# Routed rows summed in DRAM by accumulating indirect stores, in a mixture-of-experts block

## The chip, the cores and the metric

The kernel runs on one core of a Trainium2 chip. The metric is the device time of one execution in microseconds (us), lower is better. The kernel before was timed in three runs.

## The reference, cut to what matters

A gated cross-attention block is followed by a gated mixture-of-experts block. There are 4 x 1024 = 4096 tokens with 256 features each. The second half, which is where the change lies, computes:

```python
scores = sigmoid(x @ router_w)                         # 16 experts
_, top_idx = top_k(scores + expert_bias, 2)            # two experts per token
shared_out = silu(x @ sw1) * (x @ sw2) @ sw3           # hidden width 1024
routed = sum over the token's 2 experts of  (silu(x @ w1[e]) * (x @ w2[e]) @ w3[e]) * gate[e]
out = x_after_attention + tanh(g_ffn) * (shared_out + routed)      # x in the products is the layer norm of x
```

Everything is in 32-bit floats. The factor tanh(g_ffn) of the routed part is inside the gates that the kernel keeps.

## The kernel before, in words

All tokens are cut into 8 chunks of 512 (NCH = 8), a chunk into 4 tiles of 128 tokens. The kernel has two blocks.

**First block.** It runs attention and, behind it by one chunk, the layer norm and the router. It leaves three things in DRAM: the normalised rows (`xn2_rows`), their transpose (`xn2T_cols`), and cleared slots. A slot is a row of `slots_x`; each expert owns whole tiles of 128 slots, 80 tiles in all (TILES). `slot_home` holds for each slot one integer: the row of `y_rows` to which its result goes; an empty slot points at a row of its own behind the 8192 real ones. In SBUF stay `x_sb` (the residual), `hot` and `gate`.

**Second block, shared stage.** TensorE runs the shared expert on 8 chunks, each product in three passes of split operands (lines 1492 to 1494). `h_done` counts the 8 hidden tiles of each chunk. VectorE adds each finished chunk into `x_sb` (line 1400) and counts it in `y_added`. Meanwhile GpSimd places the tokens (`place`, lines 1188 to 1204): for each tile of 128 tokens and each of its two experts one indirect store of the rows and one of the homes. SyncE's queue feeds both: in a loop over pairs of chunks it waits for `h_done`, loads `xT`, waits for `rows_placed`, loads the next rows. The rows stand in the SBUF of the first two experts' weights (EARLY = 2), so these weights are loaded last (line 1127), when the last rows are placed.

**Hand-over.** When `h_done` is complete and all of w12 is loaded, ScalarE makes the high parts of the 16 experts' weights (line 1274), VectorE and GpSimd the low parts (lines 1411 and 1229). VectorE adds the last chunk to `x_sb` as its second piece of work there. TensorE starts the routed stage when all low parts are ready.

**Routed stage.** 80 tiles, software-pipelined. For a tile TensorE turns the input (1542), runs the up products of the tile's expert (1492 to 1494), turns the hidden rows (1558) and runs the down product (1565). VectorE does four pieces for each tile: `low_xs` (1418), `hidden` (1423), `turn_hidden` (1428), `outputs` (1437). `outputs(t)` copies the bank to `ys[t % 2]` after the store of tile t-2 has landed. GpSimd runs `store_tile(t)`: it waits until the store of tile t-2 has landed (`ys_stored[i]`, the semaphore of its own buffer), copies the tile's column of homes to `tile_home` (1217), waits for `ys_ready` and issues the indirect store (1221). So up to two stores are in flight.

**Last stage.** When all 80 stores have landed, SyncE loads `y_rows` chunk by chunk, twice 512 KB for each (1148), four chunks ahead. VectorE does 64 multiply-adds with the gate into `x_sb` (1475). SyncE stores each chunk to the output (1153).

Of the kernel before, what the change touches and what calls it, by code (L numbers as in the profile page):

```python
# [13 lines left out]
P = 128  # L14
# [67 lines left out]
def flamingo_block(nc, x, ctx_in, g_xattn, g_ffn, wq, bq, wk, bk, wv, bv, wo, bo,  # L82
# [20 lines left out]
    x_t = x.rearrange("b (n p) d -> p (b n) d", p=P)  # L103
    out_t = out.rearrange("b (n p) d -> p (b n) d", p=P)
# [28 lines left out]
    slot_home = nc.dram_tensor("slot_home", [TILES * P, 1], I32, kind="Internal").ap()  # L133
# [11 lines left out]

    x_sb = sbuf("x_sb", [P, NT, D])

# [19 lines left out]
    with ExitStack() as st:  # L167
# [58 lines left out]
        no_home = sb("no_home", [P, TILES], I32)  # L226
# [5 lines left out]
        gated = sb("gated", [P, 4, TOPK, E])  # L232
# [44 lines left out]
        IDENT, CONSTS = 2, 13  # L277
# [24 lines left out]
        with nc.Block() as block:  # L302
            @block.sync
            def _(sp):
# [11 lines left out]
                sp.dma_start(x_sb[:, 0:2 * CHUNK_TILES, :], x_t[:, 0:2 * CHUNK_TILES, :]).then_inc(x_loaded, 16)  # L316
# [38 lines left out]
                def step(sp, q, b, k, early, front, back, prev):  # L355
# [49 lines left out]
                    if isinstance(q, int) and q == -2:  # L405
                        for pair in range(1, B):
                            sp.dma_start(x_sb[:, 2 * pair * CHUNK_TILES:2 * (pair + 1) * CHUNK_TILES, :],
                                         x_t[:, 2 * pair * CHUNK_TILES:2 * (pair + 1) * CHUNK_TILES, :]
                                         ).then_inc(x_rest_loaded, 16)
                    if isinstance(q, int) and q == 0:  # L410

                        for u, w in enumerate((sw1, sw2)):
                            sp.dma_start(s12[:, :, u, :], w[0].rearrange("(c p) n -> p c n", p=P)
                                         ).then_inc(shared_w_loaded, 16)
                        sp.dma_start(s3, sw3[0].rearrange("(c p) n -> p c n", p=P)).then_inc(shared_w_loaded, 16)
                        sp.dma_start(slot_home.rearrange("(p t) o -> p (t o)", p=P), no_home[:]
                                     ).then_inc(slots_cleared, 16)
# [11 lines left out]
                sp.wait_ge(slots_cleared, 16 * (NCH + 1))  # L429

            @block.gpsimd
            def _(pool):
# [19 lines left out]
                const(g.iota(no_home[:], pattern=[[1, TILES]], base=TOPK * T, channel_multiplier=TILES))  # L452
# [120 lines left out]
            def _(dve):  # L573
# [45 lines left out]
                def route_step(r, u):  # L619
# [30 lines left out]
                    if u == 8:  # L650
                        last = v.tensor_tensor(gated[:], hot[:, t], score[:].rearrange(
                            "p t (o e) -> p t o e", o=1).to_broadcast([P, 4, TOPK, E]), ALU.mult)
# [297 lines left out]
    with ExitStack() as st:  # L950
# [3 lines left out]
        def ps(name):  # L954
            return st.enter_context(nc.psum_tensor(name, [P, CH], F32))

        AHEAD = 4
# [5 lines left out]


        y_rows = nc.dram_tensor("y_rows", [TOPK * T + TILES * P, D], F32, kind="Internal").ap()
# [32 lines left out]
        home = sb("home", [P, NT, TOPK], I32)  # L998
# [26 lines left out]
        home_now = [sb(f"home_now{i}", [P, CHUNK_TILES, TOPK], I32) for i in range(2)]  # L1025
        homes = sb("homes", [P, TILES], I32)
# [4 lines left out]
                for i in range(2)]  # L1031

# [26 lines left out]
        got = [sem(f"got{i}") for i in range(AHEAD)]  # L1059
        got_used = sem("got_used")  # L1060
# [4 lines left out]

        assert TOPK * NT * D <= E * KC * 2 * RH
        outs_in = w12[:].rearrange("p e c n -> p (e c n)")[:, 0:TOPK * NT * D].rearrange(
            "p (t k d) -> p t k d", k=TOPK, d=D)
# [18 lines left out]
        with nc.Block() as block:  # L1087
            @block.sync
            def _(sp):
# [24 lines left out]
                with sp.Fori(1, NCH // 2) as j:  # L1114
                    for i in range(2):

                        sp.wait_ge(h_done, HT * (j * 2 + i - 1))
                        sp.dma_start(xT[i][:], xn2T_cols[:, :, bass.ds((j * 2 + i) * CH, CH)]
                                     ).then_inc(xT_loaded[i], 16)
                    for i in range(2):  # L1120

                        sp.wait_ge(rows_placed[i], j * N_SCATTER)
                        sp.dma_start(rows[i], xn2_rows[:, bass.ds((j * 2 + i) * CHUNK_TILES, CHUNK_TILES), :]
                                     ).then_inc(rows_loaded[i], 16)
# [13 lines left out]
                sp.dma_start(homes[:], slot_home.rearrange("(t p) o -> p (t o)", p=P), allow_slow_non_contiguous=True  # L1138
# [7 lines left out]
                def load_outputs(c, i):  # L1146
                    for k in range(TOPK):
                        sp.dma_start(outs_in[:, chunk_tiles(c), k, :], y_rows[bass.ds(c * CH + k * T, CH), :].rearrange(  # L1148
                            "(t p) d -> p t d", p=P)).then_inc(got[i], 16)

                def store_out(c):
                    sp.wait_ge(got_used, c + 1)
                    sp.dma_start(out_t[:, chunk_tiles(c), :], x_sb[:, chunk_tiles(c), :]).then_inc(out_stored, 16)

                for i in range(AHEAD):
                    load_outputs(i, i)
                with sp.Fori(0, NCH // AHEAD - 1) as j:
                    for i in range(AHEAD):
                        store_out(j * AHEAD + i)
                        load_outputs(j * AHEAD + AHEAD + i, i)  # L1160
                for c in range(NCH - AHEAD, NCH):
                    store_out(c)
# [3 lines left out]
            def _(pool):  # L1166
# [10 lines left out]
                const(g.iota(home[:], pattern=[[P, NT], [T, TOPK]], base=0, channel_multiplier=1))  # L1177
# [10 lines left out]
                def place(c, i, j):  # L1188


                    after(pool, rows_placed[i], j * N_SCATTER)
                    pool.sem_inc(pool_holds, 1)
                    g.tensor_copy(idx[i][:], slot[:, chunk_tiles(c), :]).then_inc(idx_ready, 1)
                    g.tensor_copy(home_now[i][:], home[:, chunk_tiles(c), :]).then_inc(idx_ready, 1)
                    pool.wait_ge(idx_ready, 2 * c + 2)
                    pool.wait_ge(rows_loaded[i], j * 16 + 16)
                    pool.sem_inc(pool_holds, 1)
                    for t in range(CHUNK_TILES):
                        for k in range(TOPK):
                            at_slot = bass.IndirectOffsetOnAxis(ap=idx[i][:, t, k:k + 1], axis=0)  # L1200
                            pool.indirect_dma_start(out=x_rows, out_offset=at_slot, in_=rows[i][:, t, :],  # L1201
                                                    in_offset=None).then_inc(rows_placed[i], 16)
                            pool.indirect_dma_start(out=slot_home, out_offset=at_slot, in_=home_now[i][:, t, k:k + 1],  # L1203
                                                    in_offset=None).then_inc(rows_placed[i], 16)
# [19 lines left out]

# [6 lines left out]
                pool.wait_ge(homes_loaded, 16)  # L1231
                store_tile(0, 0)
# [70 lines left out]
            def _(dve):  # L1303
# [127 lines left out]
                def outputs(t, i):  # L1431
                    dve.wait_ge(down_done, t + 1)
                    if isinstance(t, int) and t < 2:
                        pass
# [30 lines left out]


                with dve.Fori(0, NCH // AHEAD) as j:
                    for i in range(AHEAD):
                        c = j * AHEAD + i
                        dve.wait_ge(got[i], j * (16 * TOPK) + 16 * TOPK)  # L1470
                        for k in range(TOPK):
                            for t in range(CHUNK_TILES):
                                tile = bass.ds(c * CHUNK_TILES + t, 1)
                                row = x_sb[:, tile, :].rearrange("p o d -> p (o d)")
                                last = v.scalar_tensor_tensor(row, outs_in[:, tile, k, :].rearrange("p o d -> p (o d)"),  # L1475
                                                              gate[:, tile, k], row, ALU.mult, ALU.add)
                            if k == 0:
                                last.then_inc(y_added, 1)
                                dve.wait_ge(y_added, NCH + c + 1)
                        last.then_inc(got_used, 1)  # L1480
# [156 lines left out]
```

## Time and profile before

| what | us |
|---|---|
| median of 3 timed runs | 977.5 (976.18 to 977.52) |
| span of the profiled execution, first to last instruction | 1076.1 |
| shared stage (about 403 to 790 us of the span) | 387 |
| hand-over, low parts of the weights (790 to 816) | 26 |
| routed stage (816 to 1034) | 218 |
| last stage (1037 to 1076) | 39 |

The profiled execution has no time recorded beside its span, and the span is 98.6 us longer than the median of the timed runs. Durations read from the trace are those of the profiled execution. The stages follow each other almost without overlap on TensorE, so each can be read by what bounds it alone.

### The profile page before, as it was taken

How to read it: one execution, taken by the hardware profiler on the slowest of the kernel's cores; microseconds unless marked ns; L12 is line 12 of the kernel's file. 1: busy time of each engine (PE TensorE's matmuls, PEld its weight loads, DVE VectorE, ACT ScalarE, POOL GpSimd, SP SyncE). 2: the span in 40 equal slices, each digit the busy share in tenths (PEclk: the TensorE clock that was granted, in tenths of full speed). 3: DMA queues.
4: the chain of work that ended last, by engine and by line, in shares of the span. 5: the costliest groups of instructions: out<-in, count | busy, mean ns of one | idle time of the engine just before them, and what ended most of it. 6: DMA issues, size and time to landing. Idle time of an engine off the chain costs nothing.

```text
span 1076.1 us, 15461 instructions
## 1 busy us (share of the span) xinstructions
PE 847.1 (79%) x4180; PEld 639.4 (59%) x4181; DVE 543.3 (50%) x1333; ACT 321.8 (30%) x608; POOL 283.4 (26%) x357
## 2 busy tenths in 40 slices
PE   5469889889889848839659938988947999999930
PEld 4136556556555536728548817866836888888820
DVE  3376657758758464504214302422375555555537
ACT  2015435445444533203113202312361222222200
POOL 3010101101101100560730370055061444444420
PEclk9868989999989978959769957998888999999975
DMA  7782853553552419621100210021161323333359
GB/s 134 187 225 59 235 142 103 133 139 106 132 141 89 139 40 331 118 79 59 54 25 19 83 49 24 0 98 39 51 90 50 98 97 97 97 97 97 97 165 333
DMA packets 123665, 117.09 MB, mean 109 GB/s; under 512 B 47855, under 2 KB 105319, under 8 KB 123623
## 3 DMA queue, kind: packets, MB, share of 16 engines
q1 hardware_dynamic: 114663, 97.67, 33.3%
q0 software_dynamic: 8960, 18.92, 5.2%
q8 instruction: 18, 0.29, 0.1%
q14 instruction: 24, 0.20, 0.1%
HBM read 57.06 MB, written 45.95 MB: 96 GB/s over the span
## 4 chain that ended last, share of the span: by engine, by line
PE 46%; issue 8%; DVE 4%; DMA 2%; SPq 1%; ACT 1%; DVEq 0%; POOL 0%; POOLq 0%; ACTq 0%
PE bank L1492 12%; PE bank L1493 12%; PE bank L1494 12%; PE bank L1565 6%; DVE w_lo L1411 2%; PE bank L1542 2%; PE bank L1558 2%; DMA w<-y_rows 1%; DVE x_sb L1400 1%; DVE x_sb L1475 1%; DMA y_rows<-ys,tile_home 0%; SPq L1148 0%; DMA xT<-xn2T_cols 0%; DVEq L1475 0%; ACT act_s L1260 0%
## 5 line engine op out<-in xcount | busy, mean ns | idle before, releaser
L1373 DVE TENSOR_TENSOR act_s<-act_s,bank 128x512 f32<-128x512 f32 x64 | 44.0, 687 | 203.5 <-ACT act_s L1260 156.7
L742 DVE TENSOR_REDUCE mx<-S 128x2 f32<-128x320 f32 x256 | 110.2, 481 | 26.2 <-PE S L905 26.1
L1221 POOL DMA_INDIRECT y_rows<-ys,tile_home x80 | 79.0, 987 | 133.7 <-DMA y_rows<-ys,tile_home 98.7
L1492 PE MATMUL bank<-xT_hi,s_hi 128*128 128x512 f32 x256 | 106.1, 414 | 9.9 <-issue 8.8
L1493 PE MATMUL bank<-xT_lo,s_hi 128*128 128x512 f32 x256 | 105.8, 413 | 9.8 <-issue 9.8
L1494 PE MATMUL bank<-xT_hi,s_lo 128*128 128x512 f32 x256 | 105.0, 410 | 7.5 <-issue 7.4
L558 ACT ACTIVATE probs<-S 128x512 f32<-128x512 f32 x160 | 91.9, 602 | 56.0 <-PE S L916 46.0
L1260 ACT ACTIVATE act_s<-bank 128x512 f32<-128x512 f32 x64 | 38.2, 598 | 231.8 <-remote 131.4
L1201 POOL DMA_INDIRECT slots_x<-w,idx x64 | 62.9, 982 | 162.2 <-DMA w<-xn_rows 140.8
L905 PE MATMUL S<-k_max,q_st 96*128 96x320 f32 x256 | 77.4, 368 | 24.8 <-DMA k_max<-stacks 18.8
L1492 PE MATMUL bank<-s_hi,act_hi 128*128 128x256 f32 x256 | 75.8, 296 | 25.7 <-issue 23.5
L1492 PE MATMUL bank<-w_hi,xsT_hi 128*128 x160 | 70.5, 441 | 20.5 <-DVE xsT_lo L1418 20.5
L1493 PE MATMUL bank<-s_lo,act_hi 128*128 128x256 f32 x256 | 75.5, 295 | 13.6 <-issue 13.6
L1494 PE MATMUL bank<-s_hi,act_lo 128*128 128x256 f32 x256 | 75.5, 295 | 13.0 <-issue 13.0
L1565 PE MATMUL bank<-w,hidT 128*128 x320 | 82.4, 380 | 0.4 <-DVE ys L1437 0.4
L905 PEld LDWEIGHTS S<-k_max,q_st 96*128 96x128 f32 x256 | 49.9, 203 | 50.7 <-issue 26.3
L916 PE MATMUL S<-q_st,k_st 98*128 98x512 f32 x128 | 67.1, 539 | 11.6 <-DMA q_st<-mT 10.8
L1423 DVE TENSOR_TENSOR hid<-hid,bank 128x256 f32<-128x256 f32 x80 | 33.7, 421 | 81.5 <-ACT hid L1285 75.3
L1492 PEld LDWEIGHTS bank<-s_hi,act_hi 128*128 128x128 f32 x256 | 51.8, 202 | 34.3 <-issue 32.0
L1203 POOL DMA_INDIRECT slot_home<-home_now,idx x64 | 62.5, 977 | 25.5 <-issue 25.5
L1376 DVE TENSOR_TENSOR act_lo<-act_s,act_hi 128x512 fp32r<-128x512 f32 x64 | 44.5, 695 | 43.9 <-ACT act_hi L1262 38.5
L1494 PEld LDWEIGHTS bank<-xT_hi,s_lo 128*128 128x128 f32 x256 | 51.2, 200 | 23.7 <-issue 12.6
(161 smaller groups left out, 1628.3 us busy)
## 6 DMA issues: line engine op xcount, KB each, us to landing
slots_x<-zeros SPq DMA_DIRECT2D x8, 1280.0 KB, 5.5
xs<-slots_x SPq DMA_DIRECT2D x80, 128.0 KB
q_st<-qh SPq DMA_DIRECT2D x128, 64.0 KB, 2.5
w<-y_rows SPq DMA_DIRECT2D x16, 512.0 KB, 8.2
w<-in_L_ffn_routed_w_dram SPq DMA_DIRECT2D x4, 1792.0 KB, 16.6
x_sb<-in_x_dram SPq DMA_DIRECT2D x4, 1024.0 KB, 7.8
q_st<-ql SPq DMA_DIRECT2D x64, 64.0 KB, 2.0
xn_rows<-xn2c SPq DMA_DIRECT2D x8, 512.0 KB, 2.7
```

Of the source, the lines that this page charges most:

```text
L558: s.activation(probs[:, g % 2, i, :], S[banks[kind, u]][:], ACT.Exp, scale=SCALE).then_inc(probs_ready, 1)
L742: v.reduce_max(mx[:, t, :, p], S[banks[kind, u]][:, 0:2 * KP].rearrange("p (k i) -> p i k", i=2), AX).then_inc(sa_read, 1)
L905: mm(bank[:, 0:2 * KP], q_st[1 - k][0:ROWS, p, t * P:(t + 1) * P], k_max[:, p, :], start=True, stop=True).then_inc(sa_done, 1)
L916: last = mm(bank[:], k_st[:, p, 3 * HALF + i % 2:3 * HALF + i % 2 + 2 * P - 1:2], q_st[k][:, p, :], start=True, stop=True)
L1201: pool.indirect_dma_start(out=x_rows, out_offset=at_slot, in_=rows[i][:, t, :], in_offset=None).then_inc(rows_placed[i], 16)
L1203: pool.indirect_dma_start(out=slot_home, out_offset=at_slot, in_=home_now[i][:, t, k:k + 1], in_offset=None).then_inc(rows_placed[i], 16)
L1221: pool.indirect_dma_start(out=y_rows, out_offset=bass.IndirectOffsetOnAxis(ap=tile_home[i][:], axis=0), in_=ys[i][:], in_offset=None).then ...
L1376: v.tensor_tensor(act_lo[m % 4][:], act_s[m % 4][:], act_hi[m % 4][:].bitcast(F32), ALU.subtract).then_inc(act_ready, 1)
L1492: mm(out_, lhs_hi, rhs_hi, start=start, stop=False)
L1493: mm(out_, lhs_hi, rhs_lo, start=False, stop=False)
L1494: return mm(out_, lhs_lo, rhs_hi, start=False, stop=stop)
L1565: last = mm(bank[6 + i][:, 0:D], hidT[i][:, r, :], w3[:, bass.ds(e, 1), r, :].rearrange("p o n -> p (o n)"), start=r == 0, stop=r == NR - 1)
```

## The change

- `y_rows` (two rows per token) is replaced by `sums` in DRAM, one row per token plus one for each slot. Both homes of a token are now the same row: its own.
- A slot's home becomes a pair: the row and, as a float, the gate. Placing therefore stores 8 bytes for each slot instead of 4 (same count of stores), and GpSimd makes one small copy more for each chunk. `homes` is loaded with both words.
- The tokens of a chunk are laid out as (partition, tile) instead of (tile, partition), so that a partition's four rows are 4 KB in one piece, in the load of x and in every store and copy of a chunk.
- `outputs` multiplies by the gate of the slot instead of copying.
- Each chunk of `x_sb` (residual and shared part) is stored in `sums` by SyncE (`store_base`) during the shared stage. Chunks 0 to 4 follow a later chunk's xT load, chunks 5 and 6 stand behind the loop with a wait for `h_done` of their own, ahead of the load of the first two experts' weights, and chunk 7 behind the late w3 load.
- `store_tile` adds into `sums` (`compute_op=ALU.add`), and it waits until the store of the tile just before it has landed, as two adds to the same row may not be in flight together.
- The last stage becomes 8 copies of 512 KB from `sums` to the output, DRAM to DRAM, issued one after the other.

```diff
+                def store_base(c):
+                    sp.wait_ge(y_added, c + 1)
+                    sp.dma_start(sums_t[:, c], x_chunks[:, c]).then_inc(base_stored, 16)
+
+                for j in range(1, NCH // 2):
                     for i in range(2):
+                        c = j * 2 + i
+                        sp.wait_ge(h_done, HT * (c - 1))
+                        sp.dma_start(xT[i][:], xn2T_cols[:, :, c * CH:(c + 1) * CH]).then_inc(xT_loaded[i], 16)
+                        if c >= 3:
+                            store_base(c - 3)
...
+                for c in range(NCH - 3, NCH - 1):
+                    sp.wait_ge(h_done, HT * (c + 2))
+                    store_base(c)
                 for i in range(2):
                     sp.wait_ge(rows_placed[i], NCH // 2 * N_SCATTER)
                 load_w12(slice(0, EARLY))
...
                 sp.wait_ge(h_done, NCH * HT)
                 load_w3(slice(LATE, E))
-                sp.dma_start(homes[:], slot_home.rearrange("(t p) o -> p (t o)", p=P), allow_slow_non_contiguous=True
+                store_base(NCH - 1)
+                sp.dma_start(homes[:], slot_home.rearrange("(t p) o -> p t o", p=P), allow_slow_non_contiguous=True
                              ).then_inc(homes_loaded, 16)
                 run_tiles(sp, 2, TILES, load_tile)
...
-                for i in range(AHEAD):
-                    load_outputs(i, i)
-                with sp.Fori(0, NCH // AHEAD - 1) as j:
...
+                for c in range(NCH):
+                    rows_ = slice(c * CH, (c + 1) * CH)
+                    sp.dma_start(out_rows[rows_, :].rearrange("(p t) d -> p t d", p=P),
+                                 sums[rows_, :].rearrange("(p t) d -> p t d", p=P)).then_inc(out_stored, 16)
...
                 def store_tile(t, i):
 
-                    if not isinstance(t, int) or t >= 2:
-                        pool.wait_ge(ys_stored[i], (t - i) * 8)
-                        pool.sem_inc(pool_holds, 1)
-                    g.tensor_copy(tile_home[i][:], homes[:, bass.ds(t, 1)]).then_inc(home_ready, 1)
+                    g.tensor_copy(tile_home[i][:], homes[:, bass.ds(t, 1), 0]).then_inc(home_ready, 1)
                     pool.wait_ge(home_ready, t + 1)
                     pool.wait_ge(ys_ready, t + 1)
+                    if not isinstance(t, int) or t >= 1:
+                        pool.wait_ge(ys_stored[1 - i], (t + i) * 8)
                     pool.sem_inc(pool_holds, 1)
                     pool.indirect_dma_start(
-                        out=y_rows, out_offset=bass.IndirectOffsetOnAxis(ap=tile_home[i][:], axis=0),
-                        in_=ys[i][:], in_offset=None).then_inc(ys_stored[i], 16)
+                        out=sums, out_offset=bass.IndirectOffsetOnAxis(ap=tile_home[i][:], axis=0),
+                        in_=ys[i][:], in_offset=None, compute_op=ALU.add).then_inc(ys_stored[i], 16)
...
                 pool.wait_ge(homes_loaded, 16)
+                pool.wait_ge(base_stored, 16 * NCH)
...
-                    v.tensor_copy(ys[i][:], bank[6 + i][:, 0:D]).then_inc(ys_ready, 1)
+                    v.tensor_scalar(ys[i][:], bank[6 + i][:, 0:D], gates_in[:, bass.ds(t, 1), 1], None, ALU.mult
+                                    ).then_inc(ys_ready, 1)
...
-                with dve.Fori(0, NCH // AHEAD) as j:
-                    for i in range(AHEAD):
-                        c = j * AHEAD + i
-                        dve.wait_ge(got[i], j * (16 * TOPK) + 16 * TOPK)
...
```

## Rows read from the trace of the kernel before

**Rows 1.** The page's first line: length of the profiled execution and its instructions.
```profile
span 1076.1 us, 15461 instructions
```

**Rows 2.** Engines by stretch: from:to, length, busy us (count), PE clock, DMA share, GB/s.
```profile
790.00:816.00 26.00, 3.74 (x17) 2.89 (x16) 23.11 (x17) 14.07 (x17) 16.35 (x6) 0.62 0.54 69
816.00:1034.00 218.00, 215.56 (x1112) 177.83 (x1110) 123.69 (x318) 59.86 (x158) 93.24 (x158) 1.00 0.29 93
1034.00:1076.00 42.00, 0.00 (x0) 0.00 (x0) 26.40 (x64) 0.00 (x0) 0.99 (x1) 0.52 0.91 305
```

**Rows 3.** The indirect store of the routed stage, line 1221: durations in ns, starts, landing.
```profile
L1221 POOL DMA_INDIRECT y_rows<-ys,tile_home x80: 984/987/1002, 822.6 to 1034.4; - x80
...
DMA to landing us min/median/max: 2.4/2.4/2.7
```

**Rows 4.** Timeline in mid routed stage: start, length, engine, line, [idle before <- releaser].
```profile
862.40 0.42 DVE L1437 COPY ys<-bank 128x256 f32<-128x256 f32 x1
...
863.61 0.99 POOL L1221 DMA_INDIRECT y_rows<-ys,tile_home  x1 [1.40 <-DMA y_rows<-ys,tile_home]
...
873.26 0.41 DVE L1437 COPY ys<-bank 128x256 f32<-128x256 f32 x1
...
874.45 0.99 POOL L1221 DMA_INDIRECT y_rows<-ys,tile_home  x1 [1.49 <-DVE ys L1437]
```

**Rows 5.** Timeline at the end of the routed stage, same columns.
```profile
1030.38 0.99 POOL L1221 DMA_INDIRECT y_rows<-ys,tile_home  x1 [1.28 <-DMA y_rows<-ys,tile_home]
...
1031.37 0.19 POOL L1217 COPY tile_home<-homes 128x1 int32 x1
1032.38 0.98 POOL L1221 DMA_INDIRECT y_rows<-ys,tile_home  x1 [0.82 <-POOL tile_home L1217]
1032.89 0.42 DVE L1437 COPY ys<-bank 128x256 f32<-128x256 f32 x1 [1.47 <-DMA y_rows<-ys,tile_home]
...
1036.87 7.58 SPq L1148 DMA_DIRECT2D w<-y_rows  x8
```

**Rows 6.** The chain that ended last, its piece for the last store: start, length.
```profile
1034.38 2.43 DMA y_rows<-ys,tile_home
```

**Rows 7.** DMA issues: out<-in, engine, count, KB each, median us from issue to landing.
```profile
xn2T_cols<-xn2T SPq DMA_DIRECT2D x8, 512.0 KB, 3.2
xT<-xn2T_cols SPq DMA_DIRECT2D x8, 512.0 KB, 4.0
w<-xn_rows SPq DMA_DIRECT2D x8, 512.0 KB, 4.5
...
w<-in_L_ffn_routed_w_dram SPq DMA_DIRECT2D x4, 256.0 KB, 3.7
k_st<-stacks SPq DMA_DIRECT2D x4, 192.0 KB, 3.0
...
homes<-slot_home SPq DMA_DIRECT2D x1, 40.0 KB, 13.9
```

**Rows 8.** DMA issues, the store of the normalised rows, same columns.
```profile
xn_rows<-xn2c SPq DMA_DIRECT2D x8, 512.0 KB, 2.7
```

**Rows 9.** Timeline around the hand-over from the shared to the routed stage.
```profile
758.44 1.98 SPq L1099 DMA_DIRECT2D w<-in_L_ffn_routed_w_dram  x4
...
786.41 1.00 SPq L1105 DMA_DIRECT2D w<-in_L_ffn_routed_w_dram  x2
...
788.29 15.25 ACT L1274 CAST w_hi<-w 128x1024 fp32r<-128x1024 f32 x16
...
790.89 1.66 DVE L1400 SCALAR_TENSOR_TENSOR x_sb<-bank,tg,x_sb 128x256 f32<-128x256 f32 x4 [0.30 <-PE bank L1494]
```

**Rows 10.** Timeline of GpSimd while it places tokens, two stores back to back.
```profile
706.87 0.96 POOL L1203 DMA_INDIRECT slot_home<-home_now,idx  x1 [0.30 <-issue]
```

**Rows 11.** Attention stage, PE alone, by stretch: busy us, clock, DMA share, GB/s.
```profile
147.00:154.00 7.00, 4.46 (x29) 1.00 0.88 190
154.00:161.00 7.00, 4.77 (x12) 0.56 0.50 92
```

More of the change, by code:

```diff
@@ L101, in flamingo_block @@
     assert SQ == 2 * CH and D == 2 * P and P < SK <= P + QUAD and HD == 16 and H == 16
-    x_t = x.rearrange("b (n p) d -> p (b n) d", p=P)
-    out_t = out.rearrange("b (n p) d -> p (b n) d", p=P)
+    x_t = x.rearrange("b (c p t) d -> p (b c) t d", p=P, t=CHUNK_TILES)
     keep = ExitStack()
@@ L231, in flamingo_block @@
         best_f = sb("best_f", [P, 4, TOPK])
-        gated = sb("gated", [P, 4, TOPK, E])
+        gated = over("no_home", 0, "gated", [P, 4, TOPK, E])
+        homes_cleared = sem("homes_cleared")
         T0, T1, M, PV = ps("T0"), ps("T1"), ps("M"), ps("PV")
@@ L451, in _ @@
                 const(g.memset(minus_half[:], -0.5))
-                const(g.iota(no_home[:], pattern=[[1, TILES]], base=TOPK * T, channel_multiplier=TILES))
+                const(g.memset(no_home[:].bitcast(F32), 0.0))
+                const(g.iota(no_home[:, :, 0], pattern=[[1, TILES]], base=T, channel_multiplier=TILES))
                 const(g.iota(iota_e[:], pattern=[[1, E]], base=0, channel_multiplier=0,
@@ L1024, in flamingo_block @@
         idx = [sb(f"idx{i}", [P, CHUNK_TILES, TOPK], I32) for i in range(2)]
-        home_now = [sb(f"home_now{i}", [P, CHUNK_TILES, TOPK], I32) for i in range(2)]
-        homes = sb("homes", [P, TILES], I32)
+        home_now = [sb(f"home_now{i}", [P, CHUNK_TILES, TOPK, 2], I32) for i in range(2)]
+        homes = sb("homes", [P, TILES, 2], I32)
         tile_home = [sb(f"tile_home{i}", [P, 1], I32) for i in range(2)]
@@ L1031, in flamingo_block @@
                 for i in range(2)]
+        gates_in = homes[:].bitcast(F32)
+        sums_t = sums[0:T, :].rearrange("(c p t) d -> p c t d", p=P, t=CHUNK_TILES)
+        out_rows = out.rearrange("b q d -> (b q) d")
         bank = [ps(f"bank{i}") for i in range(8)]
@@ L1058, in flamingo_block @@
         ys_stored = [sem(f"ys_stored{i}") for i in range(2)]
-        got = [sem(f"got{i}") for i in range(AHEAD)]
-        got_used = sem("got_used")
+        base_stored = sem("base_stored")
         out_stored = sem("out_stored")
@@ L1113, in _ @@
                 load_w3(slice(0, LATE))
[L1114 removed]
+                def store_base(c):
+                    sp.wait_ge(y_added, c + 1)
+                    sp.dma_start(sums_t[:, c], x_chunks[:, c]).then_inc(base_stored, 16)
+                for j in range(1, NCH // 2):
                     for i in range(2):
[L1117 to L1119 removed]
+                        c = j * 2 + i
[3 more added lines that the diff above has]
+                            store_base(c - 3)
                     for i in range(2):
                         sp.wait_ge(rows_placed[i], j * N_SCATTER)
[L1123 to L1124 removed]
+                        sp.dma_start(rows[i], xn2_rows[:, chunk_tiles(j * 2 + i), :]).then_inc(rows_loaded[i], 16)
+                for c in range(NCH - 3, NCH - 1):
+                    sp.wait_ge(h_done, HT * (c + 2))
+                    store_base(c)
                 for i in range(2):
@@ L1176, in _ @@
                 fl = dict(allow_small_or_imprecise_dtypes=True)
-                const(g.iota(home[:], pattern=[[P, NT], [T, TOPK]], base=0, channel_multiplier=1))
+                const(g.iota(home[:].rearrange("p (c t) -> p c t", t=CHUNK_TILES),
+                             pattern=[[CH, NCH], [1, CHUNK_TILES]], base=0, channel_multiplier=CHUNK_TILES))
                 const(g.iota(iota_p[:], pattern=[[P, MAX_TILES]], base=0, channel_multiplier=0, **fl))
@@ L1193, in place @@
                     g.tensor_copy(idx[i][:], slot[:, chunk_tiles(c), :]).then_inc(idx_ready, 1)
-                    g.tensor_copy(home_now[i][:], home[:, chunk_tiles(c), :]).then_inc(idx_ready, 1)
-                    pool.wait_ge(idx_ready, 2 * c + 2)
+                    g.tensor_copy(home_now[i][:, :, :, 0], home[:, chunk_tiles(c)].rearrange(
+                        "p (t o) -> p t o", o=1).to_broadcast([P, CHUNK_TILES, TOPK])).then_inc(idx_ready, 1)
+                    g.tensor_copy(home_now[i][:, :, :, 1].bitcast(F32), gate[:, chunk_tiles(c), :]).then_inc(idx_ready, 1)
+                    pool.wait_ge(idx_ready, 3 * c + 3)
                     pool.wait_ge(rows_loaded[i], j * 16 + 16)
@@ L1202, in place @@
                                                     in_offset=None).then_inc(rows_placed[i], 16)
-                            pool.indirect_dma_start(out=slot_home, out_offset=at_slot, in_=home_now[i][:, t, k:k + 1],
+                            pool.indirect_dma_start(out=slot_home, out_offset=at_slot, in_=home_now[i][:, t, k, :],
                                                     in_offset=None).then_inc(rows_placed[i], 16)
@@ L1464, in _ @@
                 outputs(TILES - 1, 1)
-                with dve.Fori(0, NCH // AHEAD) as j:
-                    for i in range(AHEAD):
-                        c = j * AHEAD + i
-                        dve.wait_ge(got[i], j * (16 * TOPK) + 16 * TOPK)
[L1471 to L1480, printed above, removed]
             @block.tensor
```

42 lines of the change are left out of this document (15 added, 27 removed).

## The prediction, made before the changed kernel ran

> **What bounds the kernel now.** I read the trace in this order: length of the execution, engines by stretch, the indirect store by its line, the timeline of a few tiles, the end of the routed stage with the chain that ended last, and last the hand-over, because the change moves loads past it.
>
> The execution takes 1076.1 us [rows 1]. In the routed stage TensorE is busy 215.6 of 218 us at full clock, so TensorE is the bound there, and the DMA engines are at 0.29 [rows 2]. In the last stage TensorE does nothing, the DMA share is 0.91 at 305 GB/s, and VectorE's 26.4 us lie within the transfers: that stage is bound by transfers [rows 2].
>
> The stores set the question. The 80 start between 822.63 and 1034.38 us, which is 79 periods of 211.75/79 = 2.68 us [rows 3, 6]. Each holds GpSimd for 0.99 us and lands 2.4 us after its start [rows 3]; the chain gives 2.43 for the last one [rows 6]. That the count is from the start of the instruction can be seen twice. VectorE's last `outputs` waits for the store of 1030.38 and starts at 1032.89; SyncE's first load starts at 1036.87, 2.49 after the last store's start [rows 5, 6].
>
> The second number is what GpSimd needs from a released wait to the start of a store. `ys` is ready at 862.82 and the store starts at 863.61; it is ready at 873.67 and the store starts at 874.45: 0.79 and 0.78 us [rows 4]. After the copy of `tile_home` it is 0.82 [rows 5]. Two stores with no wait between them are only 0.30 apart [rows 10]. The trace names a landed store as what released most of these stores, but its waits are for the store two tiles back, which has long landed, and the constant 0.8 us behind `ys` says that VectorE's output did it. Before the change two stores overlap, so 2.43 + 0.8 costs nothing.
>
> **The change, part by part.** Let L be the time from a store's start to its landing and o the time from a released wait to the next store's start.
>
> *The new wait.* Store t+1 now starts only after store t has landed, and the landing is the last of its three conditions whenever L + o is above the 2.68 us of TensorE. The period of the routed stage becomes P = L + o. Behind the waiting store on GpSimd stands only the next `tile_home` copy. VectorE's `outputs(t)` waits for the landing of store t-2, which is the moment at which store t-1 is about to start; its 0.42 us are over long before store t-1 lands, and `low_xs`, `hidden` and `turn_hidden` behind it fit in the same gap. TensorE, two tiles ahead, waits for these. So the loop is GpSimd and the DMA alone, and TensorE idles for P - 2.68 in each tile.
>
> *o.* From below 0.30, the gap with no wait; from above 0.82. A wait, a semaphore increment and the store follow each other exactly as they do behind `ys` today, so I take 0.8 [rows 4, 5, 10].
>
> *L.* No accumulating store is in the trace. From below it is the plain store, 2.43. From above it is the plain store with a whole load from DRAM ahead of it, 192 KB in 3.0 us: 5.4 [rows 6, 7]. In between, the store must also fetch its old rows from DRAM. For the same 512 KB tensors a store takes 2.7 and a load 4.5 us, and 3.2 against 4.0 [rows 7, 8]. Reading from DRAM is thus 1.8 or 0.8 us longer than writing from SBUF, 1.3 on average. I take L = 2.43 + 1.3 = 3.7 and P = 4.5 us. Twice the read descriptors may also lengthen the 0.99 us on GpSimd; that is inside the upper bound.
>
> The routed stage: 79 x (4.5 - 2.68) = +143.8 us, and the last landing 3.7 - 2.43 = +1.3.
>
> The Trainium skill ("DMA: Bandwidth & Descriptors", section on latency and other measured facts) puts an access to HBM at 0.2 us on average and 2 us at high load. By the 0.2 the sum would be that of the first rival below; by the 2 us it would be 79 x 0.7 = 55 us more than mine. No row here shows such an access by itself.
>
> *The gate multiply.* It takes the place of a copy of the same tile, 0.42 us [rows 4], and VectorE is busy 123.7 of 218 us [rows 2]. It is hidden by the idle half of VectorE. Without that cover it would cost its own excess over 0.42, at most some 0.1 us a tile.
>
> *The last stage.* Before: 1076.1 - 1036.8 = 39.3 us for 8.4 MB of loads and 4.2 MB of stores, 320 GB/s, and all 64 multiply-adds. After: one copy of 4.2 MB. From below it runs at 320 GB/s: 13 us, and some 2.4 for the last landing, 15. From above each byte costs a load and a store, 8.4 MB at 320 GB/s: 26, and 2.4, 29. A copied byte passes the DMA engines once, as a loaded one does, so I take a value nearer to the lower end, 20: a gain of 19.3 us. SyncE's 8 issues are hidden behind the transfers.
>
> The same page of the Trainium skill (the row on HBM row pitch) has copies between HBM tensors at 207 to 214 GB/s for rows that don't collide. By that the stage would take 4.2/0.21 = 20, and 2.4 for the landing. No row here has a copy from DRAM to DRAM.
>
> *Base stores.* Eight stores of 512 KB, 2.7 us each to land [rows 8], hide behind the shared stage's TensorE work as far as chunks 0 to 4 go: `y_added` is long past when they are issued, so SyncE is held only for the issue. But chunk 6 waits for `h_done` to be complete, and the weights of the first two experts now stand behind it. Before they were issued at 758.44, 28 us early [rows 9]. Now they go out at 786.4 plus 0.5 for the base store, take 1.98 us to issue and 3.7 to land [rows 7, 9], and share the engines with 0.5 MB of base: about 792.5. ScalarE, which began at 788.29 [rows 9], needs them all. So the high and low parts and the first routed tile shift by +4.2 us; the range of this is 3 to 7. With them shifts VectorE's addition of chunk 7, from 790.9 to 795 [rows 9]; its base store lands near 800. The load of homes, 13.9 us [rows 7], is now issued after that addition, near 797 instead of 787.5, and lands near 811 to 813. The first store needs it at 826.8, so it is covered by some 14 us of weight splitting and first tiles; with no cover it would cost up to 9.
>
> *Placing.* One copy of 0.2 us more for each chunk on an engine that is idle most of the shared stage, 8 bytes in place of 4 for the same number of descriptors: 0. The x load in 4 KB pieces: at most 1 or 2 us at the start, taken as 0.
>
> **Sum.** 4.2 + 143.8 + 1.3 - 19.3 = +130.0 us. The profiled execution would go from 1076.1 to about 1206. Its span is 98.6 us above the median of the timed runs. TensorE in the routed stage is at full clock and 99% busy, so that surplus is not there, and I add the difference unscaled: 977.5 + 130 = 1107.5. If all of the trace were stretched alike, 130 would be 118.
>
> **Rivals.**
> 1. *The read is nearly free* (L = 2.63, P = 3.43): 4.2 + 59.3 + 0.2 - 19.3 = +44, 1022 us. For it speaks that a tile's 128 KB are small beside the 512 KB of my pairs of rows. Against it: even the 192 KB load takes 3.0 us.
> 2. *The store costs two whole transfers* (L = 5.4, P = 6.2): 4.2 + 278 + 3 - 19.3 = +266, 1243 us. Rows of 1 KB, each of them read, added and written, may pass one by one.
> 3. *TensorE's clock falls.* With P = 4.5 TensorE is busy 60% of the time. One stretch of attention with 4.46 of 7 us busy has the clock at 1.00, the next with 4.77 busy at 0.56 [rows 11]. At 1.2 GHz a tile would take 2 x 2.68 = 5.4 us, and if it stayed there TensorE would be the bound: 79 x 0.9 = +71 on top, 1178 us. At 99% busy the clock is at 1.00 [rows 2], and a slower TensorE would be that busy, so I expect this in parts only.
> 4. *Not slower.* The serial order is hidden if P stays under 2.68 + (39.3 - T - 4.2)/79, with T the last stage. For T = 15 that is 2.93. It takes L = 2.43 and o at 0.30: P = 2.73, 4.2 + 4.0 - 24.3 = -16, 961 us. The place is the gap between a landing and the next store's start. Against it stand three rows with 0.8.
>
> **How the numbers follow.** Forecast (L between 3.0 and 4.6) 0.50; rival 1 (L under 3.0) 0.20; rival 2 (L above 4.6) 0.18; rival 3 0.07; rival 4 0.05. The predicted time is the forecast's, 1107 us. The range goes down into rival 1 as far as its own centre, 1020, and up into rival 2 to L = 4.85, 1200, which leaves out 2 in 10. No change can be told below 0.2%, 2 us: faster 0.05 (rival 4), same 0.01, slower 0.94.
>
> **What the profile after would show.** Stores on line 1226 or near it spaced by P, each released by the landing of the one before, and o near 0.8 behind that landing. Their landing time is L. TensorE's busy share in the routed stage near 0.6, its idle time ended by VectorE. ScalarE's first high part near 792 to 793. The last stage near 20 us, DMA alone. The prediction is wrong in its size by 79 us for each us by which L + o is off 4.5, and wrong in its sign only if stores follow each other in under 2.93 us.

## The result, and the profile after

The changed kernel takes 1106.9 us (median of 4 runs, 1103.6 to 1110.5) against 976.8 us for the kernel before (4 runs, 971.5 to 977.5). The ratio is 1.133, 95% interval 1.129 to 1.137: slower by 13.3%. The kernel before took 976.8, 969.1, 977.6 and 975.5 us in four series of runs, so each ratio below is against the kernel before of its own series.

The engines by stretch of the changed kernel, with the columns of [rows 2]: the routed stage, the last landing, the last stage.

```profile
723.00:1088.00 365.00, 237.24 (x1080) 175.58 (x1078) 114.73 (x309) 57.56 (x152) 139.66 (x158) 0.97 0.34 55
1088.00:1092.00 4.00, 0.00 (x0) 0.00 (x0) 0.00 (x0) 0.00 (x0) 1.57 (x1) 0.50 0.28 33
1092.00:1108.00 16.00, 0.00 (x0) 0.00 (x0) 0.00 (x0) 0.00 (x0) 0.00 (x0) 0.50 0.76 262
```

The routed stage is 365 us where it was 218, and TensorE is busy 65% of it, at a clock of 0.97. The last stage is 16 us of DMA. The store's own rows, as in [rows 3], with GpSimd's idle time and who waited for the stores:

```profile
L1219 POOL DMA_INDIRECT sums<-ys,tile_home x80: 1566/1566/1631, 723.0 to 1088.4; - x80
...
  DMA sums<-ys,tile_home: 143.9, 51
  DVE ys L1436: 95.6, 28
...
  DVE ys L1436: 242.2, 77
  POOL sums L1219: 146.9, 52
DMA to landing us min/median/max: 3.6/3.8/4.5
```

79 periods take 365.4 us, 4.625 us each, and a store lands after 3.8 us where it took 2.4. The chain that ended last shows a whole period (start, length, what):

```profile
899.40 3.80 DMA sums<-ys,tile_home
903.20 0.02 issue
903.23 0.02 POOLq L1218
903.25 0.52 issue
903.76 0.05 POOLq L1213
903.81 0.07 issue
903.88 0.04 POOLq L1214
903.92 0.07 issue
903.99 3.72 DMA sums<-ys,tile_home
```

Only the store and GpSimd's sequencer (POOLq) are in it: 3.80 us from the store's start to its landing, then 0.79 to the next store, of which 0.52 has nothing that the profile shows. The 3.80 us are not all transfer: GpSimd's own instruction of 1.57 us lies inside them, and experiments 8 to 10 split them. The timeline of the same stretch gives the neighbours:

```profile
899.40 1.57 POOL L1219 DMA_INDIRECT sums<-ys,tile_home  x1 [2.81 <-DMA sums<-ys,tile_home]
900.40 0.77 POOL L1213 COPY tile_home<-homes 128x1 int32 x1
903.35 0.48 DVE L1436 TENSOR_SCALAR ys<-bank,homes 128x256 f32<-128x256 f32 x1 [3.04 <-DMA sums<-ys,tile_home]
903.99 1.57 POOL L1219 DMA_INDIRECT sums<-ys,tile_home  x1 [2.82 <-DMA sums<-ys,tile_home]
```

VectorE starts `outputs` at the landing and is done at 903.83. This `ys` is stored at 908.56, behind the landing at 907.70, 3.9 us after it was ready. So where the trace names `ys` as what ended GpSimd's wait (28 of 80 stores), it was the landing: from the third store on, each `ys` is ready at least 4.5 us before its store starts. TensorE waits in turn for VectorE, as its costliest waiting group on the page says:

```profile
L1476 PE MATMUL bank<-w_hi,xsT_hi 128*128 x160 | 72.5, 453 | 132.8 <-DVE xsT_lo L1416 132.8
```

The hand-over of the changed kernel, to be held against [rows 9]:

```profile
680.26 0.33 SPq L1117 DMA_DIRECT2D sums<-x_sb  x1
680.68 2.35 SPq L1100 DMA_DIRECT2D w<-in_L_ffn_routed_w_dram  x4
...
687.38 15.24 ACT L1272 CAST w_hi<-w 128x1024 fp32r<-128x1024 f32 x16 [5.14 <-DMA w<-in_L_ffn_routed_w_dram]
...
691.28 0.34 SPq L1117 DMA_DIRECT2D sums<-x_sb  x1
691.68 0.42 SPq L1147 DMA_DIRECT2D homes<-slot_home  x1
```

The weights of the first two experts go out only after `h_done` is complete (680.26), and ScalarE waits 5.14 us for them.

The profiled execution of the changed kernel took 1110.5 us with a span of 1108.3. The first profile of the kernel before was longer than its timed runs by 98.6 us. So its span is not compared with this one; experiment 1 says which of the two is out of line.

### The profile page after: what moved, and what is told of

The parts are those of the page before. It is cut to its first block, busy times and chain, and to the rows that moved or that the text cites. A ratio compares the mean times of both kernels' runs of the same rounds, so it can differ in the third digit from the quotient of the medians.

```text
span 1108.3 us, 15340 instructions
## 1 busy us (share of the span) xinstructions
PE 848.4 (77%) x4180; PEld 629.0 (57%) x4181; DVE 510.9 (46%) x1269; ACT 322.1 (29%) x608; POOL 340.6 (31%) x366
## 3 DMA queue, kind: packets, MB, share of 16 engines
q0 software_dynamic: 16640, 18.95, 10.7%
HBM read 52.91 MB, written 50.22 MB: 93 GB/s over the span
## 4 chain that ended last, share of the span: by engine, by line
DMA 28%; PE 23%; issue 5%; DVE 4%; ACT 1%; POOLq 1%; SPq 0%; DVEq 0%; ACTq 0%
DMA sums<-ys,tile_home 27%; PE bank L1476 8%; PE bank L1477 7%; PE bank L1478 7%; DVE w_lo L1409 2%; DVE x_sb L1398 1%; DVE act_s L1371 0%; DMA w<-in_L_ffn_routed_w_dram 0%; ACT act_hi L1260 0%; ACT act_s L1258 0%; DMA xT<-xn2T_cols 0%; POOLq L1213 0%; PE bank L1549 0%; POOLq L1218 0%; POOLq L1214 0%
## 5 line engine op out<-in xcount | busy, mean ns | idle before, releaser
L1219 POOL DMA_INDIRECT sums<-ys,tile_home x80 | 125.4, 1568 | 242.5 <-DMA sums<-ys,tile_home 143.9
L1436 DVE TENSOR_SCALAR ys<-bank,homes 128x256 f32<-128x256 f32 x80 | 38.7, 483 | 242.6 <-DMA sums<-ys,tile_home 242.2
L1476 PEld LDWEIGHTS bank<-w_hi,xsT_hi 128*128 128x128 f32 x160 | 30.7, 192 | 154.3 <-issue 150.3
L1476 PE MATMUL bank<-xT_hi,s_hi 128*128 128x512 f32 x256 | 101.6, 397 | 0.9 <-DVE xT_lo L1361 0.9
L1477 PE MATMUL bank<-xT_lo,s_hi 128*128 128x512 f32 x256 | 101.1, 395 | 0.0
L1478 PE MATMUL bank<-xT_hi,s_lo 128*128 128x512 f32 x256 | 100.3, 392 | 0.0
L1283 ACT ACTIVATE hid<-bank 128x256 f32<-128x256 f32 x80 | 30.8, 385 | 228.5 <-PE bank L1478 228.5
L1549 PE MATMUL bank<-w,hidT 128*128 x320 | 85.9, 392 | 2.9 <-DVE hidT L1426 2.5
L1202 POOL DMA_INDIRECT slot_home<-home_now,idx x64 | 67.4, 1054 | 21.4 <-issue 21.4
L474 POOL TENSOR_TENSOR rstd<-ve,minus_half 128x4 f32<-128x4 f32 x8 | 8.2, 1020 | 192.5 <-DVE ve L622 192.5
```

What stands on the lines that cost most here:

```text
L1219: pool.indirect_dma_start(out=sums, out_offset=bass.IndirectOffsetOnAxis(ap=tile_home[i][:], axis=0), in_=ys[i][:], in_offset=None, comput ...
L1476: mm(out_, lhs_hi, rhs_hi, start=start, stop=False)
L1477: mm(out_, lhs_hi, rhs_lo, start=False, stop=False)
L1478: return mm(out_, lhs_lo, rhs_hi, start=False, stop=stop)
L1549: last = mm(bank[6 + i][:, 0:D], hidT[i][:, r, :], w3[:, bass.ds(e, 1), r, :].rearrange("p o n -> p (o n)"), start=r == 0, stop=r == NR - 1)
```

## The experiments

**1. The kernel before, profiled again** (no edit).

> The kernel before, unchanged, profiled once more. Theory: the stretches of its first profile in which TensorE waits for its own instructions (about 90 us, all in the shared stage) belong to that one execution; this span is near 975 us, with the first routed store near 724 us as in the profile of the changed kernel. Rival: they belong to the kernel before, and the changed kernel removed 100 us there; then this span is near 1076 us and the first store near 823 us.

Measured: 973.7 us, span 972.0. By stretch and by store:

```profile
454.00:690.00 236.00, 228.42 (x1312) 199.74 (x1311) 96.86 (x145) 78.01 (x122) 125.17 (x133) 1.00 0.30 77
...
716.00:933.00 217.00, 211.32 (x1093) 174.37 (x1091) 121.83 (x313) 58.35 (x154) 93.80 (x159) 1.00 0.29 94
933.00:972.00 39.00, 0.00 (x0) 0.00 (x0) 26.41 (x64) 0.00 (x0) 0.00 (x0) 0.50 0.97 323
```

```profile
L1221 POOL DMA_INDIRECT y_rows<-ys,tile_home x80: 983/983/999, 718.4 to 930.1; - x80
```

The shared stage has hardly a gap now (TensorE 228 of 236 us). The surplus belonged to the first profiled execution alone: its first routed store is 104 us later (822.6 against 718.4), while the routed and last stages are the same in both. In its shared stage 76 us of TensorE's idle time are recorded as waiting for its own instructions, and the granted clock is 0.84 there (403 to 790 us) against 0.98 here (403 to 690). This profile is the one to subtract from. Why the first execution differed stays open.

**2. The wait alone, on the kernel before.**

```diff
-                    if not isinstance(t, int) or t >= 2:
-                        pool.wait_ge(ys_stored[i], (t - i) * 8)
-                        pool.sem_inc(pool_holds, 1)
...
                     pool.wait_ge(ys_ready, t + 1)
+                    if not isinstance(t, int) or t >= 1:
+                        pool.wait_ge(ys_stored[1 - i], (t + i) * 8)
```

> The kernel before with the new wait alone: store t waits for the landing of store t-1, plain stores. Theory (period = landing + 0.8): 2.43 + 0.8 = 3.23 us a tile, 79 x (3.23 - 2.68) = +43 us, 1020 us. Rival (the wait is hidden, the accumulation alone costs): no change, 977 us.

Measured: 1024.1 us against 969.1 of the kernel before beside it, ratio 1.055 (1.052 to 1.059).

```profile
L1220 POOL DMA_INDIRECT y_rows<-ys,tile_home x80: 983/983/999, 720.7 to 983.4; - x80
```

The period is 262.7/79 = 3.33 us, 0.1 above the expected one. The wait alone costs 262.7 - 211.7 = 51 us in the routed stage with plain stores; it is not hidden.

**3. The changed kernel with plain stores.**

```diff
-                        in_=ys[i][:], in_offset=None, compute_op=ALU.add).then_inc(ys_stored[i], 16)
+                        in_=ys[i][:], in_offset=None).then_inc(ys_stored[i], 16)
```

> The changed kernel without the accumulation: plain stores, the wait kept (the sums are left out, a later store overwrites). Theory: period 3.23 us in place of 4.62, 79 x 1.39 = 110 us less than the changed kernel, 997 us. Rival (the wait between neighbours costs by itself, whatever the store): about 1107 us. Rival (the accumulation is all of the cost): about 960 us.

Measured: 1007.2 us, 1.039 (1.036 to 1.042) of the kernel before.

```profile
L1219 POOL DMA_INDIRECT sums<-ys,tile_home x80: 983/983/999, 717.2 to 985.0; - x80
...
DMA to landing us min/median/max: 2.4/2.6/3.9
```

Period 267.8/79 = 3.39 us, landing 2.6. The expected 997 us were 10 too few, as the period is 0.16 us above the expected 3.23. The 1.94 us by which the period grew are thus 0.71 for the wait (56 us over 79 periods) and 1.24 for the accumulation behind the wait (98 us). Both "all of it" rivals fall.

**4. Two accumulating stores in flight.** The wait for the own array's last store stands ahead of the copy of `tile_home` again.

```diff
+    sums_odd = nc.dram_tensor("sums_odd", [T + TILES * P, D], F32, kind="Internal").ap()
...
-                    if not isinstance(t, int) or t >= 1:
-                        pool.wait_ge(ys_stored[1 - i], (t + i) * 8)
+                    if not isinstance(t, int) or t >= 2:
+                        pool.wait_ge(ys_stored[i], (t - i) * 8)
...
-                        out=sums, out_offset=...
+                        out=(sums, sums_odd)[i], out_offset=...
```

> The changed kernel with two arrays of sums, even tiles into the one, odd tiles into the other, each store waiting for its own array's last one alone, so two accumulating stores are in flight; the second array is neither cleared nor added (left out). Theory: 3.8 + 0.8 = 4.6 us for two tiles is under TensorE's 5.36, the period goes back to 2.68 us and the time to 977 - 23 (last stage) + 5 (hand-over) = 959 us. Rival (GpSimd's longer instruction, 1.57 us, with the copy and the gaps around it, or the accumulation's load on the DMA engines binds): a period of 3 us or more, 985 us or more.

Measured: 957.1 us, ratio 0.989 (0.986 to 0.992), some 1% faster than the kernel before, with the second array left out of the result. The routed stage, and the timeline near its end:

```profile
720.00:934.00 214.00, 208.73 (x1079) 171.75 (x1077) 121.39 (x309) 57.61 (x152) 139.60 (x159) 1.00 0.57 94
```

```profile
925.86 1.57 POOL L1221 DMA_INDIRECT sums<-ys,tile_home  x1 [0.86 <-DVE ys L1438]
927.22 0.40 POOL L1217 COPY tile_home<-homes 128x1 int32 x1
928.43 1.57 POOL L1221 DMA_INDIRECT sums_odd<-ys,tile_home  x1 [0.80 <-POOL tile_home L1217]
929.68 0.52 POOL L1217 COPY tile_home<-homes 128x1 int32 x1
931.00 1.57 POOL L1221 DMA_INDIRECT sums<-ys,tile_home  x1 [0.80 <-POOL tile_home L1217]
...
933.58 1.57 POOL L1221 DMA_INDIRECT sums_odd<-ys,tile_home  x1 [0.82 <-DVE ys L1438]
...
937.48 5.94 SPq L1158 DMA_DIRECT2D out_dram<-sums  x8
```

With 719.8 for the first store, 79 periods take 213.8 us, 2.71 each, and TensorE is busy 209 of 214 us: it bounds the stage again, with the same accumulating store (1.57 us on GpSimd, 3.8 us to land). The accumulation costs 2 us over 79 periods where the next store does not wait for the landing. The undo shows that neither GpSimd's throughput nor the load on the DMA engines limits the stage by itself, though the accumulating stores double that load: the DMA share is 0.57 at 94 GB/s, against 0.29 at the same rate in experiment 1. GpSimd is close to its limit: at 928.43 and 931.00 its own copy of `tile_home`, not VectorE, released the store.

**5. The hand-over undone.** The base stores of chunks 5 and 6 are moved behind the loads of the first two tiles.

```diff
-                for c in range(NCH - 3, NCH - 1):
-                    sp.wait_ge(h_done, HT * (c + 2))
-                    store_base(c)
                 for i in range(2):
                     sp.wait_ge(rows_placed[i], NCH // 2 * N_SCATTER)
                 load_w12(slice(0, EARLY))
```

> The changed kernel with the weights of the first two experts and the first two tiles loaded as before, ahead of the base stores of chunks 5 and 6. Theory (hand-over delay of 4 to 5 us comes from that order): ScalarE's wait for these weights (5 us) is gone, first routed store near 718 us of the span in place of 723, the time 4.6 us less than the changed kernel's. Rival (TensorE's or VectorE's own order sets the hand-over): no change, first store at 723.

Measured: 1102.4 us, ratio 1.129 (1.123 to 1.135). Against the changed kernel's 1.133 the intervals overlap, so the times alone don't tell. The trace does: ScalarE no longer waits.

```profile
676.58 0.33 SPq L1117 DMA_DIRECT2D sums<-x_sb  x1
...
678.46 12.40 ACT L1272 CAST w_hi<-w 128x1024 fp32r<-128x1024 f32 x13
```

From `h_done` complete (the base store of chunk 6 goes out then) to the first routed store (713.3) it takes 36.7 us, against 723.0 - 680.26 = 42.7 in the changed kernel and 718.4 - 681.1 = 37.3 in the kernel before (experiment 1). The order on SyncE's queue costs 5 to 6 us.

**6. Two arrays, complete.** Experiment 4 with the second array cleared during attention, the order of experiment 5, and at the end:

```diff
+                    pool.wait_ge(copied[c], 16)
+                    pool.dma_start(out_rows[rows_, :]..., sums_odd[rows_, :]..., accum_op=ALU.add)
```

> Two arrays of sums as in the run with even and odd tiles apart, now complete: the second array is cleared during attention, the weights of the first two experts are loaded first, and at the end GpSimd adds each chunk of the second array into the output by an accumulating DMA behind its copy. Theory: 957 us of the run without the merge, less 4.6 for the hand-over, plus 4.2 MB of accumulating transfers partly beside the copies, 10 to 20 us: 963 to 972 us, about the time of the kernel before. Rival (an accumulating DMA from DRAM to DRAM is several times slower than a copy): 990 us or more.

Measured: 976.6 us, ratio 0.999 (0.996 to 1.002): no change from the kernel before.

```profile
931.77 5.42 SPq L1164 DMA_DIRECT2D out_dram<-sums  x8
936.47 0.93 POOL L1246 DMA_DIRECT2D out_dram<-sums_odd  x1 [7.02 <-DMA out_dram<-sums]
...
948.04 0.81 POOL L1246 DMA_DIRECT2D out_dram<-sums_odd  x1 [1.31 <-DMA out_dram<-sums]
950.20 0.81 POOL L1246 DMA_DIRECT2D out_dram<-sums_odd  x1 [1.36 <-DMA out_dram<-sums]
```

From 931.8 to the end at 972.3 are 40.5 us, as long as the last stage before (39.4). Two arrays take away the wait and give back the gain of the last stage. The expected 963 to 972 us were missed, as the merge takes 24 us more than the copies alone (16.2 us in the changed kernel) where 10 to 20 were expected.

**7. The layout alone, on the kernel before.** The token order of the change, so that `y_rows`, x and the output move in pieces of 4 KB; the rest as before.

```diff
-    out_t = out.rearrange("b (n p) d -> p (b n) d", p=P)
+    out_t = out.rearrange("b (c p t) d -> p (b c) t d", p=P, t=CHUNK_TILES)
...
-                const(g.iota(home[:], pattern=[[P, NT], [T, TOPK]], base=0, channel_multiplier=1))
+                pattern=[[CH, NCH], [1, CHUNK_TILES], [T, TOPK]], base=0, channel_multiplier=CHUNK_TILES
```

> The kernel before with the changed kernel's layout of tokens alone, so that y_rows, x and the output move in pieces of 4 KB, not 1 KB; the stores, the waits and the additions at the end stay. Theory (the last stage is bound by transfers at 320 GB/s with 1 KB pieces): its 12.6 MB go at up to 377 GB/s, the last stage takes 34 to 36 us in place of 39.5, 4 us less in all. Rival (the DMA engines' payload rate doesn't depend on the piece between 1 and 4 KB): no change.

The edit also writes out the two loops of the last stage.

Measured: 973.2 us against 977.6 (12 and 23 runs), ratio 0.995 (0.991 to 0.998): a gain of half a per cent, small but outside the interval.

```profile
L1148 SPq DMA_DIRECT2D w<-y_rows x16: 332/456/566, 935.4 to 954.4; - x16
```

The last stage takes 971.1 - 935.4 = 35.7 us for the same 12.6 MB (353 GB/s). SyncE issues a load in 0.46 us at the median; in experiment 1, with pieces of 1 KB, the same line took 1.24. How much of the gain is the pieces and how much the written-out loops is not separated.

**8, 9, 10. What an accumulating store is made of.** The changed kernel with only 64 of 128 rows; only 128 of 256 columns; and 64 rows with plain stores.

```diff
-                        ...ap=tile_home[i][:], in_=ys[i][:], ... compute_op=ALU.add
+    8:                  ...ap=tile_home[i][0:64, :], in_=ys[i][0:64, :], ... compute_op=ALU.add
+    9:                  out=sums.rearrange("r (h d) -> (r h) d", h=2), in_=ys[i][:, 0:D // 2], ... compute_op=ALU.add
+   10:                  ...ap=tile_home[i][0:64, :], in_=ys[i][0:64, :], ...
```

> The changed kernel, of each tile only the first 64 rows are added (the other half of the sums is left out). It looks at what makes up an accumulating store's 3.8 us. If it is work for each row (writing the descriptors on GpSimd, 1.57 us for 128 rows), GpSimd's instruction falls to 0.8 us and the landing to 3.0, and the period from 4.6 to 3.8, 65 us less in all. If it is a fixed round trip to DRAM, the landing stays at 3.6 or more.

> The changed kernel, of each of the 128 rows only 128 of 256 columns are added, to half rows of the array of sums (the sums are neither complete nor in their places). If the accumulation costs by bytes, the landing falls from 3.8 by half of the 1.2 us that lie between an accumulating and a plain store, to 3.2. If it costs by rows and round trips, it stays at 3.7 and the period at 4.5 or more.

> Plain stores of 64 rows of each tile, each behind the landing of the one before (sums and half of the rows are left out). The plain counterpart of the 64-row run: GpSimd's instruction 0.98 for 128 rows. If it is proportional to rows, 0.5 us, and the landing falls from 2.5 to 2.0. If a large part is fixed, less than 0.3 us is saved.

Each was run once, beside 975.5 us for the kernel before. The rows of the store, experiment 8, then 9, then 10:

```profile
L1219 POOL DMA_INDIRECT sums<-ys,tile_home x80: 1421/1425/1487, 718.9 to 1034.4; - x80
...
DMA to landing us min/median/max: 3.0/3.2/4.0
```

```profile
L1219 POOL DMA_INDIRECT sums<-ys,tile_home x80: 1566/1566/1630, 720.3 to 1048.9; - x80
...
DMA to landing us min/median/max: 3.2/3.3/4.1
```

```profile
L1219 POOL DMA_INDIRECT sums<-ys,tile_home x80: 920/920/928, 723.4 to 981.2; - x80
...
DMA to landing us min/median/max: 2.3/2.4/3.0
```

| store, one in flight | GpSimd us | landing us | period us | time us |
|---|---|---|---|---|
| accumulating, 128 x 256 (changed kernel) | 1.57 | 3.8 | 4.62 | 1106.9 |
| accumulating, 128 x 128 (exp. 9) | 1.57 | 3.3 | 4.16 | 1070.9 |
| accumulating, 64 x 256 (exp. 8) | 1.42 | 3.2 | 3.99 | 1056.4 |
| plain, 128 x 256 (exp. 3) | 0.98 | 2.6 | 3.39 | 1007.2 |
| plain, 64 x 256 (exp. 10) | 0.92 | 2.4 | 3.26 | 1002.0 |

The period is the landing plus 0.8 to 0.9 in each row. Half the bytes, in rows or in columns, takes 0.5 to 0.6 us off an accumulating store's landing and half the rows 0.1 to 0.2 off a plain one's. GpSimd's instruction hardly depends on the rows (1.57 to 1.42 for half of them), but it is 0.5 to 0.6 us longer when the store accumulates. So the expectation of work for each row on GpSimd (0.8 us for 64 rows) was wrong, and so was that of a fixed round trip (landing 3.6 or more). The one by bytes came near: 3.2 us expected for half the columns, 3.3 measured.

The DMA packets of the same traces tell where the time goes. The page's row of the queue that GpSimd fills, in the changed kernel and in experiment 3 (packets, MB, share of 16 engines):

```profile
q0 software_dynamic: 16640, 18.95, 10.7%
```

```profile
q0 software_dynamic: 8960, 18.95, 5.3%
```

The bytes are the same, but each of the 80 stores makes (16640 - 8960)/80 = 96 packets more: the packet records have 128 packets of 1 KB for an accumulating store and 32 of 4 KB for a plain one, with a median of 0.10 us for the small and 0.17 us for the large. Each DMA engine is busy (10.7% x 1108.3 - 5.3% x 1003.8)/80 = 0.82 us longer for each store. Counted from the store's start, as means over the 80 stores:

| store | first packet starts | last packet ends | landed |
|---|---|---|---|
| accumulating, 128 x 256 | 2.14 | 3.46 | 3.81 |
| accumulating, 128 x 128 | 2.15 | 3.00 | 3.34 |
| accumulating, 64 x 256 | 2.00 | 2.84 | 3.19 |
| plain, 128 x 256 | 1.60 | 2.22 | 2.57 |
| plain, 64 x 256 | 1.65 | 2.09 | 2.45 |

The 1.24 us between the two kinds are 0.54 before the first packet and 0.70 in the packets; the 0.35 from the last packet to the landing are the same. The first piece is about as long as what GpSimd's instruction is longer by (0.58), and stays when the columns are halved; for 64 rows it is 0.35, with an instruction longer by 0.50. The second follows the bytes: 1.32 us from first to last packet for 128 x 256, 0.84 to 0.85 for half of it. That GpSimd's longer instruction is what delays the first packet is likely, but no run separates the two. The reading of the old rows has no record of its own: both pages count 52.91 MB read from DRAM.

## Why the prediction came out right

The measured 1106.9 us lie on the predicted 1107. The hit to within 1 us is partly luck: two terms were off and partly cancelled, and the two profiled executions differ by 6 us more than the sum of the prediction. Against the second profile of the kernel before (spans 972.0 and 1108.3, +136.3):

| term | predicted | measured |
|---|---|---|
| first routed store later | +4.2 | 723.0 - 718.4 = +4.6 |
| 79 longer periods | 79 x 1.82 = +143.8 | 79 x (4.625 - 2.680) = +153.7 |
| last landing | +1.3 | 3.76 - 2.43 = +1.3 |
| last stage | -19.3 | 16.2 - 39.4 = -23.2 |
| sum | +130.0 | +136.4 |

The timed medians differ by 130.1; single executions of either kernel lie up to 7 us apart, and the profiled one of the changed kernel (1110.5) is its slowest, which covers the rest.

- *The new wait is the last of the three conditions, and the loop is GpSimd and DMA alone.* Right: the chain holds nothing else, and with two stores in flight the period is back at 2.71.
- *o = 0.8.* Right: 0.79 in the chain. The reading that the 0.8 us behind `ys` in [rows 4] is GpSimd's own delay, though the trace named a landed store, held: the same 0.8 stands behind a landing.
- *L = 3.7 from 2.43 + 1.3.* Measured 3.8, but that the size fits was luck. The bounds were far apart (2.43 and 5.4), and the value was taken from pairs of 512 KB transfers [rows 7, 8] as the price of a read from DRAM. Of the 1.24 us between the two kinds of store, 0.54 lie ahead of the first packet, beside a GpSimd instruction 0.58 us longer, which the prediction named as possible and gave no value. Only 0.70 are left for the transfer, in 128 packets of 1 KB in place of 32 of 4 KB, and whether a read of the old rows is in them is not shown.
- *The period* was undersized by 0.12 us, which is 10 us over 79: the means over the stores are 3.81 for the landing and 0.82 behind it.
- *A nearly free read.* With 0.2 us as the whole addition the landing would have been 2.63, and the trace has 3.8. The Trainium skill ("DMA: Bandwidth & Descriptors", latency and other measured facts) has 0.2 us for an access to HBM on average; no row shows an access alone, so the 3.8 neither confirm nor refute that figure.
- *The last stage.* 16.2 us, 3.8 less than taken: a copied byte passes once, as argued, at 262 GB/s over the stretch. The 207 to 214 GB/s that the Trainium skill ("DMA: Bandwidth & Descriptors", the row on HBM row pitch) has for copies between HBM tensors of another layout are below what this stage shows.
- *The gate multiply* takes 0.48 in place of 0.42 us and is hidden, as said.
- *The hand-over* was found by following SyncE's queue: +4.2 predicted, +4.6 between the two profiles (5.4 counted from `h_done`, which is complete 0.8 us earlier in the changed kernel), 6.0 by undoing it. ScalarE starts at 687.4, 7.1 us after `h_done`; 792.5 - 786.4 = 6.1 was foreseen.
- *The surplus of the first profile.* Adding the difference unscaled to the timed median was right. Scaled, it would have given 1095.
- *Rival 3 (the clock)* fell: TensorE is 65% busy at 0.97. *Rival 1* (a nearly free read) fell with L = 3.8, *rival 2* (two whole transfers) likewise. *Rival 4* needed o = 0.3, measured 0.79.

## What to carry to other kernels

Ahead of a serialising wait, write down the period it makes: landing plus the issuing engine's delay after a released wait (here 3.8 + 0.8), times the number of turns, and hold it against the period of the engine that bounds the stage (2.68). A gain at the end of the kernel, here 23 us once, has to pay for it in each of 80 turns. Before transfers are taken away from a stage that they bound, try the order of the data: the layout with 4 KB pieces gave 0.5%, and nothing else tried beat the kernel before with the whole result in place. When a store kind changes, compare the packets of the two kinds and not only their bytes: the same 128 KB went in 128 packets or in 32.

## What the runs showed of the hardware that was not expected

- An accumulating indirect store of 128 rows of 1 KB holds GpSimd for 1.57 us where a plain one takes 0.98, nearly regardless of the number of rows (1.42 and 0.92 for 64). It moves in 128 packets of 1 KB where the plain one has 32 of 4 KB, and keeps each DMA engine busy 0.82 us longer.
- Eight copies of 512 KB from DRAM to DRAM are over in 16.2 us. With eight accumulating ones of the same size behind them (experiment 6) the stage takes 40.5, so 4.2 MB of accumulation cost 24 us more; the last one is issued at 950.2 and the kernel ends at 972.3.
- One profiled execution of the kernel before was 104 us longer while GpSimd placed tokens, 76 us of it TensorE waiting for its own instructions; a second profile was not, and no timed run took as long.
